# A pause behind each group of gathers: GpSimd fills a scratch tile after every eight indirect DMAs

## The diff under test

Behind the eight gathers of each of the 195 full groups POOL sets a scratch tile `pace`, 128 partitions by 1,280 columns of fp32, to zero, raises the semaphore `paced`, and waits for it before it goes on. Nothing reads the tile. The ragged group has no such pause.

```diff
+            pace = sb("pace", [P, 1280])
+            paced = sem("paced")
...
                 for g in range(X_GROUPS):
                     gather(g, FULL, x)
+                    gp.memset(pace[:], 0.0).then_inc(paced, 1)
+                    gp.wait_ge(paced, g + 1)
                 gp.wait_ge(p_stored, 16 * BLOCKS)
                 for g in range(X_GROUPS, GROUPS):
                     gather(g, FULL, p_table)
+                    gp.memset(pace[:], 0.0).then_inc(paced, 1)
+                    gp.wait_ge(paced, g + 1)
                 gp.wait_ge(w_in2, (4 + S) * 16)
                 gather(GROUPS, RAGGED, p_table)
```

## What the kernel has to compute

```python
total_edge = concat([x[src], x[dst], edge_attr])                  # 64 + 64 + 41 columns
nbr_filter = sigmoid(bn(total_edge @ W1.T + b1, g1, bt1))          # bn: statistics over all 200,000 edges
nbr_core   = softplus(bn(nbr_filter, g2, bt2))
agg        = segment_sum(nbr_filter * nbr_core, dst, 12500)
out        = layernorm(x + (x + bn(agg, g3, bt3)))
```

## Where the time went without the edit

| | us |
|---|---|
| median of three runs | 2734.25 (2731.01 to 2735.67) |
| the profiled execution, its own time | 2747.09 |
| its span, first to last instruction | 2745.2 |
| first gather of x, last one begins | 6.87, 86.61 |
| first gather from `p_table` begins | 116.12 |
| first gather of the ragged group begins | 2229.42 |

### Its profile

The page is one execution under the profiler, slowest core; times in us unless marked ns, Lnnn a source line. Parts: engine busy times, 40 slices in busy tenths (PEclk is TensorE's granted clock), DMA queues, the critical chain, the costliest instruction groups (busy, mean ns, idle before and its releaser), DMA issues. The chain is left out here.

```text
span 2745.2 us, 20113 instructions
## 1 busy us (share of the span) xinstructions
PE 886.9 (32%) x5714; PEld 447.2 (16%) x5714; DVE 1030.1 (38%) x1548; ACT 550.1 (20%) x530; POOL 1737.1 (63%) x1674
## 2 busy tenths in 40 slices
PE   2433222222222232223222321232222310177776
PEld 1211101000000010001000100010001100167662
DVE  2223312222222222222222222122212339899997
ACT  0100000000000000000000000000000029799974
POOL 7466667666766766667666766676667631287763
PEclk7665555555555555555555555555555555599998
DMA  5455535443443444345433544466655439888952
GB/s 150 125 139 154 143 79 123 120 111 87 122 120 95 114 129 120 89 101 130 120 97 98 125 119 102 99 175 178 166 150 129 120 124 384 317 303 298 296 150 95
DMA packets 247389, 404.66 MB, mean 147 GB/s; under 512 B 66782, under 2 KB 132124, under 8 KB 234736
## 3 DMA queue, kind: packets, MB, share of 16 engines
q1 hardware_dynamic: 141417, 290.49, 35.8%
q0 software_dynamic: 50048, 51.30, 10.0%
q10 hardware_dynamic: 55819, 61.63, 6.7%
HBM read 295.52 MB, written 107.76 MB: 147 GB/s over the span
## 5 line engine op out<-in xcount | busy, mean ns | idle before, releaser
L400 POOL DMA_INDIRECT rows<-p_table,src_idx x1496 | 1411.3, 943 | 724.6 <-issue 441.6
L471 PE MATMUL z_ps<-into_z,with_w 128*64 128x512 f32 (+1 forms) x784 | 373.7, 1051 | 1070.9 <-issue 909.2
L574 ACT ACTIVATE z_sb<-z_ps 128x512 f32<-128x512 f32 x196 | 115.6, 596 | 2008.8 <-remote 1320.1
L724 DVE TENSOR_TENSOR z_sb<-z_sb,xg_ps 128x512 f32<-128x512 f32 x141 | 96.2, 682 | 950.4 <-remote 565.3
L696 DVE TENSOR_TENSOR into_z<-d_in,node_ps 84x1024 f32<-84x1024 f32 x196 | 235.5, 1202 | 190.1 <-DMA d_in<-dst_f 118.8
L447 PE MATMUL xg_ps<-ident,rows 128*128 128x128 f32 x564 | 155.1, 429 | 340.9 <-DMA rows<-p_table,src_idx 218.0
L1016 POOL TENSOR_TENSOR h_buf<-h_buf,s_all 128x1536 f32<-128x1536 f32 x66 | 223.5, 3431 | 59.3 <-ACT h_buf L987 59.3
L471 PEld LDWEIGHTS z_ps<-into_z,with_w 128*64 128x64 f32 x784 | 59.1, 202 | 1148.1 <-issue 1094.8
L447 PEld LDWEIGHTS xg_ps<-ident,rows 128*128 128x128 f32 x564 | 100.1, 215 | 563.8 <-DMA rows<-p_table,src_idx 302.4
L724 DVE TENSOR_TENSOR z_sb<-z_sb,q_ps 128x512 f32<-128x512 f32 (+1 forms) x47 | 31.7, 675 | 378.1 <-remote 335.1
L726 DVE BATCH_NORM_STATS2 stats<-z_sb 128x512 f32 (+1 forms) x196 | 135.7, 692 | 52.8 <-DVEq L721 18.7
(11 more groups left out here) (149 smaller groups left out, 721.5 us busy)
## 6 DMA issues: line engine op xcount, KB each, us to landing
s_all<-edge_mem SPq DMA_DIRECT2D x102, 768.0 KB, 7.3
d_in<-dst_f SPq DMA_DIRECT2D x97, 672.0 KB
edge_mem<-z_sb ACTq DMA_DIRECT2D x97, 512.0 KB
into_z<-e_main SPq DMA_DIRECT2D x98, 336.0 KB
near<-near_mem SPq DMA_DIRECT2D x65, 504.0 KB, 4.6
near_mem<-near_one SPq DMA_DIRECT2D x97, 336.0 KB
rows<-p_table,src_idx POOLq DMA_INDIRECT x1496
agg<-edge_mem SPq DMA_DIRECT2D x8, 768.0 KB
```

Of the source, the lines that this page charges most:

```text
L400: gp.indirect_dma_start(out=to[0:size.tile, t, h, :], out_offset=None, in_=table, in_offset=bass.IndirectOffsetOnAxis(ap=which, axis=0)).t ...
L471: mm = pe.matmul(to[h * F:(h + 1) * F, 0:w], which(h)[0:height], into_z[s][0:height, h, 0:w], start=first, stop=last)
L574: act.activation(z_sb[s][:, 0:size.half], z_ps[s % 2][:, 0:size.half], ACT.Copy).then_inc(e_copied, 1)
L724: v.tensor_tensor(z, z, xg_ps[s][:, part], ALU.add).then_inc(z_copied, 1)
```

## Timing with the edit

The kernel now needs 0.56% less time.

The changed kernel takes 2718.99 us (median of five, 2712.68 to 2720.83), the kernel before beside it 2733.76: a ratio of 0.9944, 95 % interval 0.9933 to 0.9954. The medians lie 14.8 us apart, where 28 us were forecast. A second set of runs gave 0.9968 (0.9957 to 0.9979), 8.9 us; the two intervals do not overlap, so the gain itself differs from set to set.

The account below looks back on a forecast made before the run. Something behind the gathers was taken to need 11.2 to 11.3 us a group, with POOL waiting out the rest. -7 - 18.5 - 3 = -28.5 us from 2747.09 gives 2718.6; less 12.8 (median offset), 2706; range 2689 to 2729.

Parts of the forecast that it names:

- The budget: Something behind the gathers takes 11.2 to 11.3 us a group; POOL issues them in 9.98 and must wait out the difference.
- The prologue: Start, while POOL gathers x: prompt announcements end the wait for `p_table`; its first gather begins at 97.6 instead of 116.12, -18.5 us.
- The 187 groups: Groups reading `p_table`: pauses of 231.9 us in all, covered by POOL's present waits; gain 0 to 14.4 us, taken as -7.
- the cover's surplus: In the 187 groups: 246.3 us of standing still less 231.9 of pauses, 14.4 us at most; half was taken.
- The 246.3 us: Time POOL stands still in the 187 groups beyond its gathers and their gaps, 1.317 us a group, expected to cover the pauses.
- The end: From the last wait to the coefficients, 19.8 us: prompt announcements could save some 6 us, taken as -3.
- The pause: Net cost on POOL behind each group: memset of 1.16 us plus half of 0.16, so 1.24 us, bounds 1.0 to 1.5.
- What would show it: Signs: 195 memsets of 1.16 us, POOL's remote waits under 36 us, first `p_table` gather near 98, ACT's and DVE's waits nearly vanish.
- The pause didn't come on top: Rival: in the 187 groups the waits stay and pauses add to them; +242 us in full (chance 0.17), +110 in part (0.10).
- It was not too long: Rival: at a pause of 1.5 us a group takes 11.48 us; +13 us in all, 2747; chance 0.11.
- The prologue did gain: Rival that it doesn't: loads and stores keep announcements late there, x gathers end 9.9 us later; 2737 us, chance 0.10.
- Identifying the Most-Contended Engine: Rule against the forecast: POOL, busiest at 63 %, bounds the stage, so each microsecond added counts; sum +232 us.

Follow-up runs that it names:

- the double pause: The changed kernel with two memsets of 1280 columns, each waited for, behind each of the 195 groups; 2944.93 us, ratio 1.0775 to the kernel before.
- p_groups_only: The changed kernel with the pause only behind the 187 groups that read `p_table`, none behind the x groups; 2731.33 us, ratio 0.9999 to the kernel before.
- x_groups_only: The changed kernel with the pause only behind the eight groups that read x, none behind the `p_table` groups; 2716.87 us, ratio 0.9946 to the kernel before.
- before_again: The kernel before, unchanged, run once more for a second profile in the last set; 2748.34 us, ratio 0.9999.
- half_pause: The changed kernel with a `pace` tile of 640 columns instead of 1280; 2739.44 us, ratio 1.0018 to the kernel before.
- every_fourth: The changed kernel with four memsets of 1152 columns behind every fourth group instead of one of 1280 behind each; 2733.17 us, ratio 0.9999 to the kernel before.
- after_again: The changed kernel, unaltered, run once more in the last set; 2739.63 us, ratio 0.9968 to the kernel before.

## Looking back

### Why the prediction was right, and where it was too high

**The budget.** Right, and now tied to the gathers: in ten of the eleven runs with eight gathers of 128 rows, with a pause anywhere or nowhere, a group takes 11.24 to 11.38 us; in the eleventh, the double pause, POOL itself is the bound. (The spread of 0.14 us is 26 us over 187 groups, more than the whole change.) It goes with the number of gathers, not with their rows: some 1.41 us for each (11.26 / 8), where POOL issues one each 1.248. What takes the 1.41 us is not named by any row. It is not the transfer of the rows, which keeps up with POOL. That it is one thing in line behind POOL, which PE's announcements must pass too, was argued from the traces; it fits all runs but was not seen.

**The prologue** (-18.5 us). Right in place and size: -18.3 in the set with both kernels, -16.0 between p_groups_only and x_groups_only. The cause is right too, though the announcements became less prompt than forecast: the last store goes out at 70.92, where 51.8 + 6, some 58 us, was worked out, but that is still in time. Its size would follow from the price: 64 gathers of x cost 64 x 1.41 = 90.2 us, so before they are through at 6.87 + 90.2 = 97.1. There, 9.7 us after POOL has ended its last gather of x, the late copies end and the blocks follow at once:

```profile
97.28 0.60 ACT L561 ACTIVATE s_all<-q_ps 128x512 f32<-128x512 f32 x1 [3.60 <-remote]
```

In the six runs without pauses in the x groups this copy starts at 95.8 to 97.3 us. The next gather comes at 116.12: 19 us in which, by this argument, nothing is in line. The change lets it come at 97.29.

**The 187 groups** (-7 us, at most -14.4). This is the step that failed in size. The half taken for the cover's surplus was wrong: the sum measured 0 (p_groups_only, -2.7 to +2.2) or a loss (+8.7 in the set with both). If the groups cost what their gathers cost, as the runs with fewer gathers say, replacing a wait by a pause can't gain anything; it can only lose when the pause doesn't fit. The 246.3 us did cover the pauses, but with nothing left over; they were the price's remainder: 11.30 - 9.98 = 1.32 us a group, all of it needed.

**The end** (-3 us). Also too high: +0.8 in the set with both. The 19.8 us of the earlier trace rows and the changed kernel's 11.3 are two draws; the other runs with eight gathers of 128 rows and no double pause gave 13.7 to 18.9 (before_again 16.7).

So of the sum of 28.5 us 18.5 stood on the right ground, 10 did not, and the later groups took up to 9 back. The median came out at -14.8 and -8.9, a half and a third of the forecast. That 2718.99 lies inside the range owes much to the range's width, 40 us; the second set's 2739.63 lies outside of it, though mainly because everything was longer there.

**The pause** (1.24 us net, bounds 1.0 to 1.5): 1.15, inside the bounds. (The upper one takes 0.04 us for the handing over, which no row shows; with the 0.16 of the selects it is 1.6.) **What would show it:** the memsets' row and the first gather came as described (1.18 us; 97.29). The remote waits fell to 22.8 us, and to 42.1 in the second profile, above the 36 named. The waits of ACT's copies and DVE's adds did not nearly vanish: 1320.1 to 975.7 and 565.3 to 420.7 us, in the set with both 1220.9 to 1057.5 and 603.5 to 543.6. A pause of 1.15 us brings POOL to 11.14 us a group, which is still under the price; only the double pause, above it, made them prompt.

**The rivals.** The pause didn't come on top: 187 of them cost -0.2 us in p_groups_only, where 187 x 1.15 = 215 were the price in full. It was not too long; POOL's 11.14 us stayed under 11.27. The prologue did gain. The Trainium skill, page "Perfetto Trace Analysis", section "Identifying the Most-Contended Engine", takes the engine with the highest occupancy for the bottleneck. The trace doesn't agree here: POOL, the busiest, went from 63 to 73 % of the span in a faster kernel. It agrees with the double pause (75 %), where POOL's own 12.4 us exceed the price of the gathers.

**Open.** Why the groups cost 0.05 to 0.08 us more in some runs with pauses (half_pause, every_fourth, after_again) than in a run of their set without; and what the 1.41 us are. The Trainium skill, page "DMA: Bandwidth & Descriptors", section "Why a DMA increments its semaphore by 16 and not by 1", says that a DMA of GpSimd makes all 16 engines post their increment whatever the shape of the transfer. The traces agree in the count: a gather has 16 packets of data and 16 of 4 bytes, with 128 rows as with 64 (50,048 packets for 1,564 gathers in both). A price for each gather that doesn't depend on its rows would fit that, as would others; no run here isolates it.

### What to carry to other kernels

Before a wait is filled or replaced, ask whether it is slack or the remainder of a price: change the number of the operations that feed it (here four gathers for eight, -37 %) and see whether the time goes with it. If it does, as here, neither rests nor a faster issue help inside the stage; what helped was fewer operations, or a start of the next ones where the wait before them was slack, as in the 19 us of this prologue. And take the terms of a small change from both kernels in one set of runs: 16 us between sets are more than this whole change.

### What the runs showed of the hardware

A gather by indirect DMA took POOL 0.943 us for 128 rows and 0.899 for 64, so its issue hardly depends on the rows; in a steady stream each costs 1.41 us, 11.24 to 11.38 for eight, whether or not POOL pauses between the groups (1.34 to 1.38 for one less). Its last packet begins 2.3 us (median of the kernel before) after the gather does. While POOL issues faster than the price, PE's announcements reach ACT, DVE and POOL late, in the stretch shown by 25 us, and ACT by 14.0 us in the mean of the kernel before; at 12.45 us for eight gathers they reach it within 0.6 us. A memset of 1,280 columns of fp32 on POOL took 1.18 us and one of 640 columns 0.65; a gather behind it starts 0.27 us later if it waits for the memset, 0.16 if it doesn't.
